# A transformer block on one core: a new prologue and end, and in step 6 the exponentials ahead of q's rounding

## The chip, the cores and the metric

The kernel is one program on 1 core of a Trainium2 chip. Its time is the device time of one execution in microseconds (us). TensorE (PE) multiplies matrices, VectorE (DVE), ScalarE (ACT) and GpSimd (POOL) work elementwise, and SyncE (SP) issues DMAs, as ScalarE does too. Each engine works through its own instructions in order and waits on semaphores.

## The reference

A transformer block for 16 batches of 256 tokens of width 256, with 16 heads of width 16; the condition `c` scales and shifts both layer norms.

```python
def _adaln(x, c, Wss, bss):
    h = (x - mu) * rsqrt(var + 1e-5)
    s, sh = split(silu(c) @ Wss + bss, 2)
    return (1 + s)[:, None] * h + sh[:, None]
h = _adaln(x, t_vec, Wss1, bss1)
q, k, v = heads(h @ Wqkv + bqkv)
scores = q @ k.T / sqrt(16) + attn_mask + attn_bias     # key padding: big_neg
x = x + merge(softmax(scores) @ v) @ Wproj + bproj
h2 = _adaln(x, t_vec, Wss2, bss2)
return x + gelu(h2 @ Wmlp1 + bmlp1) @ Wmlp2 + bmlp2     # exact gelu
```

## The kernel before

Every product is made of three matmuls of fp32r halves (L973 to L975 in `products`: hi by hi, hi by lo, lo by hi), so each operand is split: a rounding to `hi` on ScalarE or VectorE, and a subtraction to `lo` on VectorE (GpSimd for weights).

**Prologue.** SP issues the loads in a fixed order. `load_x(b)` waits for the load of batch b - 1 before it issues (L230), and what is behind it on SP waits too: `load_x(2)`, `load_x(3)` and the first part of W2 stand ahead of the pad rows and of all saves of q and k. TensorE makes the modulation (16 small matmuls, `modulation`), transposes the bias rows and x of batch 0, then makes q, k and v of batch 0, the bias table (`bias_products`), q of batch 1 and k of batch 1 (into `job_x`). q and k of a batch go through DRAM (`qk_parts`): they are saved after their split and come back by `load_rows` into `stack`, 12 loads of 128 KB a batch. For batch 0 SP saves q and k half by half and loads the rows of one half of the heads, ScalarE's queue those of the other. The first scores wait for them.

**Loop over the batches.** Each engine's `batch(b, ...)` has 8 steps `s`, written out by hand, one for a pair of heads. Per step TensorE makes scores of pair `s`, transposes the shifted scores of pair `s - 3` (from step 3 on; before that of the last batch's), and does one further job: attention products, v of batch b + 1 (step 1), x transposes (3), q of batch b + 2 (5), transposes of the output (6), k of batch b + 2 (7). VectorE adds the bias and takes the row maximum of two units a step (`bias_and_max`, L793, two custom instructions and two accumulator reads a unit), GpSimd subtracts the maximum (L350), ScalarE takes the exponential of the transposed pair in two instructions (`exp_unit`, L500). Scores of a pair wait until VectorE is through with the unit that last used their PSUM bank: those of pair 7 for unit 12, those of pair 0 of the next batch for unit 15. q of batch b + 2 is in `job_y`: ScalarE rounds it (`round_q`, L487), VectorE subtracts (`split_q`, L778), and TensorE puts k of batch b + 2 into the same bank only when that is done.

```python
for s in range(PAIRS):            # VectorE
    bias_and_max(b, 2 * s)
    if s == 6 and nxt2:
        split_q(b + 2)
    bias_and_max(b, 2 * s + 1)
```

**End.** In the last two batches parts of the first MLP chunks run in the free places. Behind them ScalarE takes GELU of chunk 0, VectorE rounds it and subtracts (`split_gelu`), and from chunk 1 on the MLP chunks follow one another, bound by TensorE.

## Time and profile before

| | |
|---|---|
| median of 3 runs | 565.64 us (564.46 to 568.21) |
| the profiled execution | 567.36 us |
| its span, first to last instruction | 565.6 us |
| TensorE / VectorE / GpSimd / ScalarE busy | 535.2 / 426.6 / 340.3 / 313.8 us |
| mean granted TensorE clock | 0.970 |
| DMA | 56.05 MB, mean 99 GB/s |

Busy time says which engine has no room; the chain says which work the end waited for; a wait counts only where it lies on that chain. All times of rows are from the start of the span.

### The profile page before, as it was taken

Reading aid. Unit: us, or ns where it says so; the run is one execution under the profiler, and the core shown is the slowest. Engines: PE = TensorE matmul, PEld = TensorE weight load, DVE = VectorE, ACT = ScalarE, POOL = GpSimd, SP = SyncE. Lnnn points to the kernel's source line nnn. Section 1 sums busy time; section 2 is a strip of 40 time slices with the busy share of each in tenths; the row PEclk is TensorE's granted clock in tenths of the full one; section 3 lists DMA queues with packets and bytes.
Section 4 is the critical chain, followed back from the end, with each engine's and each line's share of the span. In section 5 each row is a group of like instructions: output and inputs, shape, how many; then the busy total and the mean of one; then the engine's idle time right before and its main releaser. Section 6 shows DMA issues by size and latency. Waiting matters only on the chain.

```text
span 565.6 us, 19337 instructions
## 1 busy us (share of the span) xinstructions
PE 535.2 (95%) x6408; PEld 472.8 (84%) x6408; DVE 426.6 (75%) x1638; ACT 313.8 (55%) x661; POOL 340.3 (60%) x347
## 2 busy tenths in 40 slices
PE   3689999999999999999999999998999999999998
PEld 3688777877878878787787887778999999999998
DVE  3537588988998998998989888767666567665753
ACT  4223577776777776777778777663234322343240
POOL 3617699898898898889999888861111211112100
PEclk9866699999999999999999999999999999999999
DMA  8494558869767776877976766000000000000101
GB/s 309 153 158 95 112 105 178 145 113 175 151 103 159 154 114 143 176 119 156 189 159 98 149 132 111 6 2 20 19 19 19 19 31 25 19 19 19 37 20 38
DMA packets 38893, 56.05 MB, mean 99 GB/s; under 512 B 4743, under 2 KB 31693, under 8 KB 38861
## 3 DMA queue, kind: packets, MB, share of 16 engines
q1 hardware_dynamic: 37904, 54.05, 45.9%
q10 hardware_dynamic: 956, 1.61, 1.4%
q8 instruction: 16, 0.26, 0.2%
q14 instruction: 17, 0.13, 0.1%
HBM read 34.63 MB, written 20.99 MB: 98 GB/s over the span
## 4 chain that ended last, share of the span: by engine, by line
PE 89%; DVE 6%; issue 3%; DMA 1%; ACT 0%; DVEq 0%; POOL 0%; ACTq 0%; POOLq 0%
PE trans_ps L1040 11%; PE attn_ps L1056 10%; PE scores_ps L1024 10%; PE job_y L973 6%; PE attn_ps L973 5%; PE attn_ps L975 5%; PE attn_ps L974 5%; PE job_y L974 4%; PE job_y L975 4%; PE scores_ps L973 4%; PE scores_ps L975 4%; PE scores_ps L974 4%; PE job_y L982 3%; PE job_x L973 2%; DVE shifted L793 2%
## 5 line engine op out<-in xcount | busy, mean ns | idle before, releaser
L350 POOL TENSOR_TENSOR shifted<-shifted,row_max 128x512 f32<-128x512 f32 x256 | 260.9, 1046 | 43.3 <-DVE row_max L793 42.9
L793 DVE CUSTOM_DVE_ANT_0 shifted<-scores_ps,bias 128x256 f32<-128x256 f32 x512 | 186.3, 420 | 42.8 <-PE scores_ps L1024 38.9
L1040 PE MATMUL trans_ps<-ident,shifted 64*128 64x64 f32 x2048 | 88.9, 227 | 4.1 <-issue 2.2
L345 POOL TENSOR_TENSOR ln_rs<-ln_ve,minus_half 128x2 f32<-128x2 f32 x32 | 22.5, 702 | 115.7 <-DVE ln_ve L671 115.7
L1040 PEld LDWEIGHTS trans_ps<-ident,shifted 64*128 64x128 f32 x2048 | 80.5, 142 | 10.3 <-issue 9.9
L500 ACT ACTIVATE probs_t<-trans_ps 128x512 f32<-128x512 f32 x128 | 69.5, 597 | 30.0 <-PE trans_ps L1040 28.9
L500 ACT ACTIVATE more_probs<-trans_ps 128x512 f32<-128x512 f32 x128 | 69.7, 600 | 23.9 <-PE trans_ps L1040 23.8
L452 ACT ACTIVATE hT<-job_y,mod 128x256 f32<-128x256 f32 x32 | 16.3, 563 | 104.5 <-PE job_y L982 104.5
L1024 PE MATMUL scores_ps<-stack 49*128 49x256 f32 x512 | 65.9, 334 | 4.4 <-DVE row_max L793 3.7
L973 PE MATMUL attn_ps<-w_hi,gelu_hi 128*128 128x256 f32 x240 | 68.2, 284 | 1.1 <-DVE gelu_lo L861 1.1
L974 PE MATMUL attn_ps<-w_lo,gelu_hi 128*128 128x256 f32 x240 | 67.0, 279 | 0.0
L975 PE MATMUL attn_ps<-w_hi,gelu_lo 128*128 128x256 f32 x240 | 66.9, 279 | 0.0
L1024 PEld LDWEIGHTS scores_ps<-stack 49*128 49x128 f32 x512 | 40.4, 189 | 27.2 <-issue 19.4
L973 PE MATMUL scores_ps<-hT_hi,w_hi 128*128 128x256 f32 x176 | 49.6, 282 | 0.0
L975 PE MATMUL scores_ps<-hT_hi,w_lo 128*128 128x256 f32 x176 | 49.5, 281 | 0.0
L974 PE MATMUL scores_ps<-hT_lo,w_hi 128*128 128x256 f32 x176 | 49.5, 281 | 0.0
L973 PEld LDWEIGHTS attn_ps<-w_hi,gelu_hi 128*128 128x128 f32 x240 | 45.1, 188 | 1.3 <-issue 1.3
L974 PEld LDWEIGHTS attn_ps<-w_lo,gelu_hi 128*128 128x128 f32 x240 | 45.1, 188 | 0.0
L975 PEld LDWEIGHTS attn_ps<-w_hi,gelu_lo 128*128 128x128 f32 x240 | 45.1, 188 | 0.0
L861 DVE TENSOR_TENSOR gelu_lo<-shifted,gelu_hi 128x512 fp32r<-128x512 f32 x60 | 41.5, 692 | 2.0
L793 DVE DVE_READ_ACCUMULATOR2_ANT row_max<- 128x1 f32 x512 | 42.3, 83 | 0.0
L937 DVE TENSOR_TENSOR result<-attn_ps,tokens 128x512 f32<-128x512 f32 x15 | 10.4, 691 | 39.1 <-PE attn_ps L975 39.1
(179 smaller groups left out, 1294.6 us busy)
## 6 DMA issues: line engine op xcount, KB each, us to landing
stack<-qk_parts SPq DMA_DIRECT2D x186, 128.0 KB
qk_parts<-qk SPq DMA_DIRECT2D x30, 512.0 KB, 6.0
tokens<-in_x_dram SPq DMA_DIRECT2D x16, 256.0 KB, 5.1
out_dram<-result SPq DMA_DIRECT2D x15, 256.0 KB, 2.1
probs_t<-in_L_cond_Wmlp_dram SPq DMA_DIRECT2D x1, 1024.0 KB, 7.9
result<-in_L_cond_Wmlp_dram SPq DMA_DIRECT2D x4, 256.0 KB, 5.5
stack<-pad_scores SPq DMA_DIRECT2D x64, 4.0 KB
qk_parts<-qk SPq DMA_DIRECT2D x4, 256.0 KB, 2.7
```

The costliest lines, as they stand in the source:

```text
L345: pool.tensor_tensor(ln_rs[:], ln_ve[:], minus_half[:], ALU.pow).then_inc(ln_rstd, 1)
L350: pool.tensor_tensor(s, s, row_max[:, u, :].unsqueeze(2).to_broadcast([P, 2, S]), ALU.subtract).then_inc(shift_done, 1)
L500: act.activation(probs_of_pair[p].rearrange("p j t (q r) -> p (j t q) r", r=P)[:, :, 64 * half:64 * half + 64], trans_ps[half][:].rearrang ...
L793: dve.tensor_tensor_reduce(out=shifted[:, u % 8, qt], in0=scores_ps[SCORE_BANKS[u]][:, qt], in1=bias[:, qt], scale=1.0, scalar=-FLT_MAX, o ...
L861: dve.tensor_tensor(g_lo[:, part], gelu[:, part], g_hi[:, part].bitcast(F32), ALU.subtract).then_inc(gelu_split, 1)
L973: pe.matmul(out, l_hi, r_hi, start=(n == 0 and not begun), stop=False)
L974: pe.matmul(out, l_hi, r_lo, start=False, stop=False)
L975: last = pe.matmul(out, l_lo, r_hi, start=False, stop=(n == len(terms) - 1))
L982: last = pe.transpose(job_y[:, c, t * P:(t + 1) * P], xhat[:, t, c * P:(c + 1) * P], ident[:])
L1024: last = pe.matmul(scores_ps[SCORE_BANKS[2 * p + half]][:, qt], stack[rows, p // 4, 0, p % 4, qt * P:(qt + 1) * P], stack[rows, p // 4, 1, ...
L1040: last = pe.transpose(trans_ps[half][:, k, (2 * kt + qt) * 64:(2 * kt + qt + 1) * 64], shifted[rows, 2 * (p % 4) + k, qt, kt * P:(kt + 1) ...
L1056: last = pe.matmul(attn_ps[32 * k:32 * k + 32, g], v_ones[:, kt, h, :], probs_of_pair[h // 2][:, h % 2, kt], start=(kt == 0), stop=(kt == ...
```

## The change

- Prologue, SP: `load_x(2)` goes behind the pads, `load_x(3)` and `load_w2(0)` behind the row loads of batch 0. SP saves only q of batch 0; ScalarE's queue saves k (`save_first`), half 0 ahead of its evacuation of v, half 1 behind h of batch 1.
- The key padding is loaded second on ScalarE's queue, and GpSimd makes the pad rows ahead of its first power.
- TensorE transposes the bias rows between two halves of the modulation; the modulation's bias and its 1 are added in one pass from PSUM (two instructions), and the q bias is scaled from PSUM.
- The V part of the QKV weights is rounded by ScalarE and subtracted by GpSimd (both were on VectorE).
- k of batch 1 moves from the prologue to step 2 of batch 0, its rounding and split to step 3.
- Step 6 of every batch: ScalarE does the two exponentials first and `round_q` behind them.
- End: ScalarE, not VectorE, rounds GELU of chunk 0; the split of h2 of chunk 1 goes one unit forward in the last batch.

```diff
@@ -210,6 +210,18 @@
...
+        def save_first(eng, t, x0, split):
+            eng.wait_ge(split, t + 1)
+            eng.dma_start(parts[0, x0:x0 + 2, t].rearrange("x d h n -> (d h) x n"),
+                          qk[:, x0:x0 + 2, t].bitcast(F32)).then_inc(first_saved[t], 16)
+        def load_first(eng, half):
+            for t in range(2):
+                eng.wait_ge(first_saved[t], 32)
+                load_rows(eng, 0, t, half)
         def heads_apart(w, c, half):
@@ -239,16 +251,12 @@
...
             sp.dma_start(wproj_raw, w_proj.rearrange("(t p) n -> p t n", p=P)).then_inc(ld_proj, 16)
-            load_x(2)
-            load_x(3)
...
                 sp.dma_start(w2_raw, w_mlp2.rearrange("(t p) n -> p t n", p=P)[:, 2 * n:2 * n + 2]).then_inc(ld_w2, 16)
-            load_w2(0)
@@ -271,9 +279,9 @@
...
-            def load_half(b, t, halves=(0, 1)):
-                for half in halves:
+            def load_half(b, t):
+                for half in range(2):
                     load_rows(sp, b, t, half)
@@ -295,14 +303,12 @@
...
             place_pads(0, 1)
-            for j in range(2):
-                for x0, split in ((Q_LO, q_split), (K_HI, k_split)):
-                    sp.wait_ge(split, j + 1)
-                    sp.dma_start(parts[0, x0:x0 + 2, j].rearrange("x d h n -> (d h) x n"),
-                                 qk[:, x0:x0 + 2, j].bitcast(F32)).then_inc(first_saved[j], 16)
+            load_x(2)
             for t in range(2):
-                sp.wait_ge(first_saved[t], 32)
-                load_half(0, t, halves=(0,))
+                save_first(sp, t, Q_LO, q_split)
+            load_first(sp, 0)
+            load_x(3)
+            load_w2(0)
             load_x(4)
@@ -355,16 +361,20 @@
...
+            pool.memset(pad_rows[:, 0], 1.0).then_inc(pad_rows_ready, 1)
+            pool.wait_ge(ld_pad, 16)
+            pool.tensor_scalar(pad_rows[:, 1], pad_keys[:], PAD_SCORE, None, ALU.mult).then_inc(pad_rows_ready, 1)
             rstd(0)
...
                                    heads_apart(wqkv_hi, *part).bitcast(F32), ALU.subtract).then_inc(wqkv_split, 1)
-            pool.memset(pad_rows[:, 0], 1.0).then_inc(pad_rows_ready, 1)
-            pool.wait_ge(ld_pad, 16)
-            pool.tensor_scalar(pad_rows[:, 1], pad_keys[:], PAD_SCORE, None, ALU.mult).then_inc(pad_rows_ready, 1)
             rstd(1)
+            pool.wait_ge(wqkv_rounded, 5)
+            v = slice(2 * H, 3 * H)
+            pool.tensor_tensor(wqkv_lo[:, :, v], wqkv_raw[:, :, v], wqkv_hi[:, :, v].bitcast(F32),
+                               ALU.subtract).then_inc(wqkv_split, 1)
             for n in range(8):
@@ -424,6 +434,7 @@
...
             act.dma_start(cnd, cond).then_inc(ld_cond, 16)
+            act.dma_start(pad_keys[:], key_padding).then_inc(ld_pad, 16)
             for dst, src in ((qk_rows, b_qkv[0:2 * H]), (bias_rows[0:2], b_qkv[2 * H:3 * H]), (bias_rows[2:6], b_ss1),
@@ -431,7 +442,6 @@
...
             act.activation(sigmoid_den[:], job_x[:, :, 0:B], ACT.Exp, scale=-1.0).then_inc(cond_exp, 1)
-            act.dma_start(pad_keys[:], key_padding).then_inc(ld_pad, 16)
@@ -521,6 +531,7 @@
...
                 act.activation(heads_apart(wqkv_hi, *part), heads_mixed(wqkv_raw, *part), ACT.Copy).then_inc(wqkv_rounded, 1)
+            act.activation(wqkv_hi[:, :, 2 * H:3 * H], wqkv_raw[:, :, 2 * H:3 * H], ACT.Copy).then_inc(wqkv_rounded, 1)
             act.dma_start(wss_raw[1], w_ss2.rearrange("(t p) n -> p t n", p=P)).then_inc(ld_wss2, 16)
@@ -536,13 +547,13 @@
...
                     normalize_x(1, 1)
+            save_first(act, 0, K_HI, k_split)
+            evacuate_v(0, job_x, 0)
+            scale_high(1)
+            save_first(act, 1, K_HI, k_split)
             act.wait_ge(ld_proj, 16)
             round_weights(wproj_raw, wproj_hi[:])
-            evacuate_v(0, job_x, 0)
-            for t in range(2):
-                act.wait_ge(first_saved[t], 32)
-                load_rows(act, 0, t, 1)
-            scale_high(1)
+            load_first(act, 1)
             act.wait_ge(consts_ready, 1)
@@ -563,6 +574,12 @@
...
+            def round_gelu(j):
+                act.wait_ge(gelu_ready, 2 * j + 2)
+                act.wait_ge(attended, 2 * B)
+                act.activation(gelu_hi[:, 2 * j:2 * j + 2], gelu[:, 2 * j:2 * j + 2], ACT.Copy).then_inc(gelu_rounded, 1)
             def save_up(j):
@@ -573,7 +590,7 @@
...
                 for s in range(PAIRS):
-                    if s == 0 and nxt:
+                    if s == (0 if k_ps is job_y else 3) and nxt:
                         round_k(b + 1, k_ps)
@@ -588,8 +605,6 @@
...
                         install_v(b, odd)
-                    if s == 6 and nxt2:
-                        round_q(b + 2)
                     if chunk is not None and (chunk, s) in ((0, 6), (1, 0), (1, 2), (1, 6)):
@@ -597,6 +612,8 @@
...
                             exp_unit(b - 1, s + 5, half)
+                    if s == 6 and nxt2:
+                        round_q(b + 2)
                     if s == 7 and nxt3:
@@ -629,8 +646,12 @@
...
             evacuate_attn(B - 1, 1)
+            round_gelu(0)
+            round_gelu(1)
             gelu_part(0, 2)
+            round_gelu(2)
             gelu_part(0, 3)
+            round_gelu(3)
             gelu_part(1, 0)
@@ -713,33 +734,24 @@
...
-            dve.wait_ge(ld_qkv, 16)
-            dve.tensor_scalar(wqkv_raw[:, :, 0:H], wqkv_raw[:, :, 0:H], SCALE, None, ALU.mult).then_inc(wq_scaled, 1)
             dve.wait_ge(ld_rows, 16 * 5)
...
                             qk_rows.rearrange("t (m h d) -> t m h d", d=D, h=2)).then_inc(qk_rows_ready, 1)
-            def split_wv():
-                v = slice(2 * H, 3 * H)
-                dve.tensor_copy(wqkv_hi[:, :, v], wqkv_raw[:, :, v]).then_inc(wqkv_rounded, 1)
-                dve.wait_ge(wqkv_rounded, 5)
-                dve.tensor_tensor(wqkv_lo[:, :, v], wqkv_raw[:, :, v], wqkv_hi[:, :, v].bitcast(F32),
-                                  ALU.subtract).then_inc(wqkv_split, 1)
+            dve.wait_ge(ld_qkv, 16)
+            dve.tensor_scalar(wqkv_raw[:, :, 0:H], wqkv_raw[:, :, 0:H], SCALE, None, ALU.mult).then_inc(wq_scaled, 1)
             dve.wait_ge(cols_transposed, 1)
-            dve.tensor_copy(bias_cols[:], scores_ps[2][:, 0, 0:22]).then_inc(cols_ready, 1)
-            dve.wait_ge(cols_ready, 1)
-            dve.tensor_scalar(bias_cols[:, 0:2], bias_cols[:, 0:2], SCALE, None, ALU.mult).then_inc(bq_scaled, 1)
+            dve.tensor_copy(bias_cols[:, 2:22], scores_ps[2][:, 0, 2:22]).then_inc(cols_ready, 1)
+            dve.tensor_scalar(bias_cols[:, 0:2], scores_ps[2][:, 0, 0:2], SCALE, None, ALU.mult).then_inc(cols_ready, 1)
+            dve.wait_ge(cols_ready, 2)
...
                 dve.wait_ge(mod_products, layer + 1)
-                m = slice(4 * layer, 4 * layer + 4)
-                dve.tensor_tensor(mod[:, m], attn_ps[:, layer, 0:4 * B].rearrange("p (m b) -> p m b", b=B),
-                                  b_ss_col[:, m].unsqueeze(2).to_broadcast([P, 4, B]), ALU.add).then_inc(mod_sum, 1)
-                dve.wait_ge(mod_sum, layer + 1)
-                scales = mod[:, 4 * layer:4 * layer + CT]
-                dve.tensor_scalar(scales, scales, 1.0, None, ALU.add).then_inc(mod_ready, 1)
+                sums = attn_ps[:, layer, 0:4 * B].rearrange("p (m b) -> p m b", b=B)
+                for m, plus in ((slice(4 * layer, 4 * layer + CT), 1.0), (slice(4 * layer + CT, 4 * layer + 2 * CT), 0.0)):
+                    ps = sums[:, m.start - 4 * layer:m.stop - 4 * layer]
+                    dve.scalar_tensor_tensor(mod[:, m], ps, plus, b_ss_col[:, m].unsqueeze(2).to_broadcast([P, CT, B]),
+                                             ALU.add, ALU.add).then_inc(mod_ready, 1)
@@ -753,7 +765,7 @@
...
                 dve.wait_ge(x_transposed, 1)
-                dve.wait_ge(mod_ready, 1)
+                dve.wait_ge(mod_ready, 2)
                 for t in range(CT):
@@ -838,11 +850,10 @@
...
                     shift_of(1)
-            split_wv()
             dve.wait_ge(ld_bias, 16 * 4)
             dve.tensor_tensor(bias[:], mask_raw[:], bias[:], ALU.add).then_inc(bias_ready, 1)
+            split_scaled(1)
             add_qkv_bias(0, 0, 4, qk_bias_products)
-            split_scaled(1)
             dve.wait_ge(x_loaded, 48)
@@ -856,7 +867,8 @@
...
                 part = slice(2 * j, 2 * j + 2)
-                dve.tensor_copy(g_hi[:, part], gelu[:, part]).then_inc(gelu_rounded, 1)
+                if not (isinstance(c, int) and c == 0):
+                    dve.tensor_copy(g_hi[:, part], gelu[:, part]).then_inc(gelu_rounded, 1)
                 dve.wait_ge(gelu_rounded, 4 * c + j + 1)
@@ -871,8 +883,10 @@
...
                         split_q(b + 2)
+                    if s == 6 and chunk == 1:
+                        split_h2(1)
                     bias_and_max(b, 2 * s + 1)
-                    if s == 0 and nxt:
+                    if s == (0 if k_ps is job_y else 3) and nxt:
                         split_k(b + 1, k_ps)
@@ -902,8 +916,6 @@
...
                         first_residual(b - 2)
-                    if s == 6 and chunk == 1:
-                        split_h2(1)
                     if s == 7 and prev:
@@ -1001,7 +1013,9 @@
...
             def v_tiles(b, ps):
-                if ps is job_y:
+                if isinstance(b, int) and b == 1:
+                    pe.wait_ge(q_split, 4)
+                elif ps is job_y:
                     pe.wait_ge(k_split, 2 * b + 2)
@@ -1094,22 +1108,24 @@
...
-            def modulation(layer, loaded):
+            def modulation(layer, loaded, m0=0, m1=4):
                 pe.wait_ge(loaded, 16)
-                for m in range(4):
+                for m in range(m0, m1):
                     for c in range(CT):
...
                                          siluT[:, c], start=(c == 0), stop=(c == CT - 1))
-                last.then_inc(mod_products, 1)
+                if m1 == 4:
+                    last.then_inc(mod_products, 1)
             pe.wait_ge(siluT_ready, 1)
-            modulation(0, ld_wss1)
-            transpose_x(0)
+            modulation(0, ld_wss1, m1=2)
             pe.wait_ge(ld_rows, 16 * 5)
...
             pe.transpose(scores_ps[2][:, 0, 4:22], bias_rows, ident[0:18, 0:18]).then_inc(cols_transposed, 1)
+            modulation(0, ld_wss1, m0=2)
+            transpose_x(0)
@@ -1128,11 +1144,9 @@
...
             pe.wait_ge(shift_split, 1)
-            pe.wait_ge(mod_sum, 1)
+            pe.wait_ge(mod_ready, 2)
             bias_products(0, 4, qk_bias_products)
             q_tiles(1)
-            pe.wait_ge(v_evacuated, 1)
-            k_tiles(1, job_x)
             pe.wait_ge(consts_ready, 1)
@@ -1176,10 +1190,13 @@
...
                         v_tiles(b + 1, job_y)
+                    if s == 2 and not prev:
+                        pe.wait_ge(v_evacuated, 1)
+                        k_tiles(1, job_x)
                     if s == 2 and prev2:
...
                     if s == 4 and not prev:
-                        pe.wait_ge(mod_sum, 2)
+                        pe.wait_ge(mod_ready, 4)
                         bias_products(4, 6, v_bias_products)
@@ -1206,7 +1223,7 @@
...
             batch(0, prev=False, prev2=False)
-            pe.wait_ge(mod_sum, 2)
+            pe.wait_ge(mod_ready, 4)
             pe.wait_ge(qkv_bias_ready, 2)
```

## Rows read from the trace of the kernel before

**Rows 1.** The page, parts 1, 2 and 4: busy time, clock by slices, chain.
```profile
PE 535.2 (95%) x6408; PEld 472.8 (84%) x6408; DVE 426.6 (75%) x1638; ACT 313.8 (55%) x661; POOL 340.3 (60%) x347
...
PEclk9866699999999999999999999999999999999999
...
PE 89%; DVE 6%; issue 3%; DMA 1%; ACT 0%; DVEq 0%; POOL 0%; ACTq 0%; POOLq 0%
```

**Rows 2.** Timeline of TensorE, 180 to 204: start, duration (us), operation, [idle before, releaser].
```profile
181.70 0.66 PE L1040 MATMUL trans_ps<-ident,shifted 64*128 64x64 f32 x16
...
183.02 0.51 PE L1024 MATMUL scores_ps<-stack 49*128 49x256 f32 x4 [0.16 <-DVE row_max L793]
...
184.23 0.39 PE L973 MATMUL job_y<-hT_hi,wqkv_hi 128*128 128x256 f32 x1
...
185.87 0.50 PE L1024 MATMUL scores_ps<-stack 49*128 49x256 f32 x4
...
192.16 0.66 PE L1040 MATMUL trans_ps<-ident,shifted 64*128 64x64 f32 x16
...
203.37 0.50 PE L1024 MATMUL scores_ps<-stack 49*128 49x256 f32 x4 [0.16 <-DVE row_max L793]
```

**Rows 3.** Timeline of ScalarE, 180 to 203.
```profile
181.68 0.84 ACT L487 ACTIVATE qk<-job_y,qkv_bias 128x256 fp32r<-128x256 f32 x2 [0.63 <-PE job_y L975]
182.41 1.08 ACT L500 ACTIVATE probs_t<-trans_ps 128x512 f32<-128x512 f32 x2
...
192.86 1.09 ACT L500 ACTIVATE more_probs<-trans_ps 128x512 f32<-128x512 f32 x2 [0.34 <-PE trans_ps L1040]
```

**Rows 4.** Timeline of VectorE, 180 to 203.
```profile
182.45 0.42 DVE L793 CUSTOM_DVE_ANT_0 shifted<-scores_ps,bias 128x256 f32<-128x256 f32 x1
...
182.79 0.87 DVE L778 SCALAR_TENSOR_TENSOR qk<-job_y,qkv_bias,qk 128x256 fp32r<-128x256 f32 x2
...
185.29 0.42 DVE L793 CUSTOM_DVE_ANT_0 shifted<-scores_ps,bias 128x256 f32<-128x256 f32 x1
```

**Rows 5.** Timeline of TensorE in the prologue.
```profile
11.49 0.27 PE L1112 MATMUL scores_ps<-ident,attn_t 18*128 18x18 f32 x1
...
16.19 0.55 PE L973 MATMUL scores_ps<-hT_hi,wqkv_hi 128*128 128x256 f32 x1 [4.43 <-DVE hT_lo L763]
...
24.67 0.39 PE L973 MATMUL job_x<-wqkv_hi,hT_hi 128*128 128x256 f32 x1 [3.02 <-DVE wqkv_lo L726]
...
34.11 0.58 PE L973 MATMUL job_y<-hT_hi,wqkv_hi 128*128 128x256 f32 x1 [1.31 <-DVE hT_lo L700]
...
39.33 0.50 PE L1024 MATMUL scores_ps<-stack 49*128 49x256 f32 x4
```

**Rows 6.** Timelines of GpSimd and VectorE in the prologue.
```profile
5.24 0.71 POOL L345 TENSOR_TENSOR ln_rs<-ln_ve,minus_half 128x2 f32<-128x2 f32 x1 [3.72 <-DVE ln_ve L671]
...
12.78 0.91 DVE L742 TENSOR_SCALAR mod<-mod 128x32 f32<-128x32 f32 x1
13.79 0.99 DVE L758 TENSOR_SCALAR hT<-job_y,mod 128x256 f32<-128x256 f32 x2
```

**Rows 7.** Timeline of SP's DMA queue, 0 to 30.
```profile
9.66 7.75 SPq L231 DMA_DIRECT2D tokens<-in_x_dram  x2
...
23.65 2.02 SPq L301 DMA_DIRECT2D qk_parts<-qk  x4
26.70 2.73 SPq L210 DMA_DIRECT2D stack<-qk_parts  x6
```

**Rows 8.** DMA issues, 0 to 76 us: count, KB each, us to landing.
```profile
pad_keys<-in_mask_BxS_bf_dram ACTq DMA_DIRECT2D x1, 4.0 KB, 5.4
```

**Rows 9.** Busy time in a stretch; last: clock, DMA share, GB/s.
```profile
34.00:36.00 2.00, 1.89 (x9) 1.89 (x10) 1.13 (x6) 0.00 (x0) 0.65 (x1) 0.50 1.06 145
```

**Rows 10.** Waits of TensorE: us in total, times, longest.
```profile
PE job_y L973 <- DVE hT_lo L693: 1.8, 2, 1.5
...
PE attn_ps L973 <- DVE gelu_lo L861: 1.1, 1, 1.1
```

More of the change, by code:

```diff
@@ L166, in build_block @@
         cond_exp, cond_chain = sem("cond_exp"), sem("cond_chain")
-        cond_transposed, siluT_ready, mod_products, mod_sum, mod_ready = (sem(n) for n in (
-            "cond_transposed", "siluT_ready", "mod_products", "mod_sum", "mod_ready"))
+        cond_transposed, siluT_ready, mod_products, mod_ready = (sem(n) for n in (
+            "cond_transposed", "siluT_ready", "mod_products", "mod_ready"))
         wq_scaled, wqkv_rounded, wqkv_split = sem("wq_scaled"), sem("wqkv_rounded"), sem("wqkv_split")
@@ L172, in build_block @@
         ones_placed = sem("ones_placed")
-        bias_ready, bq_scaled = sem("bias_ready"), sem("bq_scaled")
+        bias_ready = sem("bias_ready")
         ln_stats, ln_moments, ln_var_eps, ln_rstd, ln_shift, xhat_ready = (sem(n) for n in (
```

## Prediction

> **What bounds the kernel now.** I read the page first. TensorE is busy for 535.2 of 565.6 us and the chain that ended last lies on it for 89%, VectorE having 6% [rows 1]. Whatever makes TensorE wait is therefore paid in full, and what the other engines win is worth only the TensorE wait that it ends. The clock line of the page shows the one stretch where TensorE is slow while busy: slices 2 to 5, 14 to 71 us, at 0.8, 0.6, 0.6, 0.6, and nines from there on [rows 1]. So the kernel has three parts: a prologue up to the first scores at 39.33 us [rows 5], the loop over the batches, and an MLP part in which TensorE never waits. The change touches the first, one step of each batch, and the seam between the second and the third. Then I laid the timelines of TensorE, ScalarE and VectorE beside each other for steps 6 and 7 of a batch in the middle [rows 2 to 4], and last the prologue [rows 5 to 9] and the seam [rows 10].
>
> **Step 6, the term that decides.** What the reader is to see in [rows 2 to 4] is how tight the two steps are. TensorE transposes pair 3 from 181.70. ScalarE rounds q at 181.68, in a pause, and begins the two exponentials at 182.41. That is 0.71 us behind the start of the transposes. At 192.16 the transposes are followed by exponentials at 192.86, 0.70 us later, on a ScalarE that had idled 0.34 us for them [rows 2, 3]. So 0.70 us is what transposes take to release ScalarE, and at 181.70 the rounding costs the exponentials nothing: put first, they would still start at 182.41. The change gains nothing there, and the rounding goes from the pause to behind them. Two exponentials are 1.09 us with the next instruction able to start 0.97 us on (taken as 1.0), so the rounding starts at about 183.4, takes 0.84 [rows 3] and ends at 184.25. In the trace it ends at 182.52: 1.7 us later.
>
> Who waits? VectorE's program holds the subtraction of q (L778) between unit 12 and unit 13 of bias and maximum, and its place is not changed. Unit 12 ends at 182.87, the subtraction starts at 182.79, with no wait [rows 4]. After the change it must wait until about 184.32 (184.25 and 0.07 for the signal): 1.53 us later. Behind it on VectorE stand units 13, 14 and 15; the last custom instruction starts at 185.29 and its end with its accumulator read is near 185.72 [rows 4]. TensorE's next scores need unit 15, and start at 185.87 [rows 2], 0.15 us behind that end; the same 0.15 lies between unit 12's end (182.87) and the scores at 183.02, which the trace does put down to VectorE [rows 2]. So the scores of the next batch have no slack over VectorE, and the 1.53 us reach them whole. On the way the K products (184.23) wait for the subtraction too, whose 0.87 us would end at 185.19, 0.85 of a microsecond more than the trace has [rows 2, 4]; this is contained in the 1.53. Nothing later in the batch gives it back, since TensorE is full there. The price is 1.5 us in each batch that has a batch two further on, 14 of the 16. In the first of them the clock is low and the K products take longer (24 such matmuls take 5.2 us from 34.11 to 39.33, so 12 take 2.6, against 1.64 us from 184.23 to 185.87 [rows 2, 5]), which covers some 0.9 of it. Sum: 13 x 1.53 + 0.6 = +20.5 us. Bounds: 16 us if 0.3 us of small waits elsewhere vanish per batch; nothing in the rows makes it more than 22, but for the clock.
>
> **The prologue.** The modulation sums become two instructions that read PSUM, in place of a sum and a second pass (0.91 us at 12.78), and the bias columns are transposed between two halves of the modulation. TensorE's jobs there are the same and end at 11.76; h of batch 0 can follow them at 12.0 instead of 13.79 [rows 5, 6], so the first q products start at 14.4, not 16.19: 1.8 us. The Trainium skill (SBUF — State Buffer, Who interferes with whom) says that VectorE and GpSimd exclude each other on a shared port pair; GpSimd's subtractions ran beside that 0.91 us pass, and by this rule the new instructions, with PSUM as a source, are free of it. That bears on how the 1.8 us arises and not on its size.
>
> The V weights are split by ScalarE and GpSimd, not behind VectorE's splits. TensorE waited 3.02 us for it up to 24.67 [rows 5]. GpSimd gets to it at about 16.6, before the q and k products end at 19.9 (14.4 and the 5.46 us from 16.19 to 21.65, where the wait began), so the whole wait goes, 24.67 becoming 19.9. The 1.31 us wait for h before 34.11 goes too, as the h subtraction no longer stands behind the bias sums [rows 5]. With the clock as it was, q of batch 1 then ends near 30.7: 19.9, and the 14.66 us from 24.67 to 39.33, less the 1.31 and less the 2.6 of K of batch 1. Those K products no longer stand ahead of the first scores but in step 2 of batch 0, where TensorE waited for VectorE; I take 1.1 us of them as hidden there (bounds 0 and 2.6): 1.5 us stay.
>
> Next is what becomes late: the stack. SP issued x(2) and then sat 7.75 us over x(2) and x(3), saved q and k from 23.65 and issued the row loads from 26.70 [rows 7]. Now x(2) goes behind the pads, x(3) and w2 behind the loads, and q saves go as each half is ready. The K saves stand on ScalarE's queue: the first behind its last rounding, which I put at 20.7 (all of this runs 1.8 us ahead of the trace), the second behind the V evacuation and h of batch 1, which need TensorE's jobs of 19.9 to 23.4: about 24.5. With the 3 us from first save to first load that the trace has [rows 7], the loads of half 0 start at 23.5 from SP and 25 from ScalarE, those of half 1 at 27 to 28. 12 loads of 128 KB at 145 GB/s, the rate of 34 to 36 us [rows 9], are 10.8 us; half 0 is in at 30 to 31.5, half 1 at about 35 to 38, before the scores of pair 4 ask at about 42. First scores at 31.0, then, against 39.33: 8.3 us, and 6.8 us after the 1.5 of K. Bounds: 4 us, if the loads begin no earlier than 25.5 or if VectorE, whose statistics of x(3) now wait for a load issued at 28.4 behind the rows (landing near 36), holds TensorE for 2 us; 10 us if the clock is up in part of it. The pads move ahead of GpSimd's first power, which started at 5.24 [rows 6]. The pad mask took 5.4 us to land when it was issued beside the large loads [rows 8]; issued at about 1.2 it is there by 6.6 at the latest, which with its scaling is some 2 us on VectorE's first chain. Cover: the loads beside it are then only beginning, so I take nothing. The mask puts the five small row loads behind it some 0.3 us back, and they are asked for halfway through the modulation: nothing either.
>
> **The seam.** The second MLP half's h split moves ahead of unit 13: TensorE waited 1.5 us for it [rows 10], and the one unit taken from in front of it is 0.7 us. Rounding GELU on ScalarE takes four casts from VectorE, but ScalarE's queue must place them between its GELUs; TensorE waited 1.1 us there [rows 10], and I find 0.7 us of it gone. Bounds 0 and 1.5 each way; taken -1.4.
>
> **Sum.** On the profiled execution of 567.36 us (span 565.6 and 1.8 around it): 567.4 + 20.5 - 6.8 - 1.4 = 579.7. The median of the three runs, 565.64, is 1.7 below that execution; the same +12.3 on it gives 577.9. The runs spread over 0.7%, so 1% is about what can be told from no change.
>
> **Rivals.** *The clock comes up early* (not slower by over 1%). Slices 3 to 5 at 0.6 mean some 30 us at 1.2 GHz instead of 2.4 [rows 1]; 34 to 36 us shows 0.50 with TensorE busy for 1.89 of 2.00 us [rows 9]. About 20 of the 30 lie behind the first scores. If the gapless prologue brings 2.4 GHz sooner and keeps it through batch 0, work there takes 1.64/2.6 of its time and some 7 us come back: 571. It decides from 6.6 us on. For it: the 3 us wait before 24.67 is gone. Against it: the level stayed low through long stretches without any wait. Chance 0.10. The Trainium skill (TensorE: Matmul & The Clock Gate, Part 1) says that activity releases the throttle, which is this rival's ground.
>
> *No delay in the loop* (faster): if q's rounding were not late for VectorE, only the gains stay, 565.6 - 8.2 = 557.4. It needs exponentials that start by 180.9, ahead of the transposes that feed them, or VectorE behind schedule by 1.5 us at unit 12; neither is in the rows. Chance 0.10, a third of it for partial forms that end between 560 and 571.
>
> *The clock falls in the loop.* The light stretch from 181.7 to 184.2 grows by 0.9 us of waiting before the K products and 0.7 behind them. If TensorE drops to 1.2 GHz there for some 4 us of work in 12 batches, that is 2 us each: 602. All those slices showed 9 [rows 1]. Chance 0.08.
>
> *The prologue gives little*, as its new first scores wait for the rows: 36 us instead of 31 makes 583. Chance 0.12.
>
> **How the numbers follow.** The forecast, 574 to 582, has 0.60, with 577.9 as its middle. 566 to 588 takes in the early clock and the poor prologue. Faster by over 1% (below 560) has the rest of the second rival, 0.07, and 0.02 for it together with the first: 0.09. Within 1%: 0.13, the first rival and those partial forms. Slower: 0.78, the forecast and the other two, less that 0.02.
>
> **What would show it.** Right: VectorE idle about 1.4 us ahead of L778 once per batch, waiting for ScalarE; the K products and the next scores waiting for VectorE; a batch of 21.9 us instead of 20.35 (from 183.02 to 203.37) [rows 2]; first scores at 30 to 32 us; nothing but a shift from the MLP on. Wrong: exponentials of pair 3 that start over 0.2 us sooner behind the transposes, a batch still of 20.4 us, or a clock line without its sixes.

## The result, and the profile after

The changed kernel takes 583.14 us (median of 4 runs, 581.73 to 584.22) against 565.05 us (4 runs, 563.78 to 568.21): a ratio of 1.030, 95% interval 1.026 to 1.033. The change costs 18 us. That is slower, as forecast. It lies 5 us above the 577.9 in the middle of the forecast, 1 us outside the 574 to 582 that had the chance of 0.60, and inside the wider 566 to 588.

The profiled execution took 583.13 us, span 581.3, so 15.7 us more than the profiled span of before. The profiled execution of before was itself 2.3 us above its median here (567.36 against 565.05), which is the rest of the 18.1.

The page, parts 1, 2 and 4, beside [rows 1]:

```profile
PE 534.5 (92%) x6408; PEld 470.8 (81%) x6408; DVE 421.7 (73%) x1632; ACT 318.2 (55%) x666; POOL 341.4 (59%) x348
...
PEclk9967998999999999999999899999999999999999
...
PE 81%; DVE 5%; issue 5%; ACT 5%; DMA 2%; ACTq 1%; DVEq 0%
```

TensorE has the same work (534.5 us, 535.2 before) in a longer span, so the 15.7 us are waiting. On the chain it fell from 89% to 81%, and ScalarE, which had 0%, has 5%. Of the digits 8, 6, 6, 6 a 6 and a 7 are left, and two slices inside the loop (87 to 102 and 320 to 334 us) show an 8 where there were nines.

The waits of TensorE (us in total, times, longest), beside [rows 10]:

```profile
PE job_y L985 <- DVE qk L790: 14.1, 14, 1.0
PE scores_ps L1038 <- DVE row_max L805: 6.8, 21, 0.6
PE scores_ps L1038 <- DMA stack<-qk_parts: 5.8, 1, 5.8
PE scores_ps L985 <- DVE hT_lo L775: 2.4, 1, 2.4
PE job_y L994 <- ACT shifted L574: 0.8, 1, 0.8
```

In the first line the K products wait for the subtraction of q, once in each of 14 batches. Before, TensorE had waited for that subtraction once in the whole span, for 0.3 us.

Steps 6 and 7 of a batch, timeline of TensorE, beside [rows 2] (the transposes that were at 181.70 are at 183.57):

```profile
183.57 0.66 PE L1054 MATMUL trans_ps<-ident,shifted 64*128 64x64 f32 x16
...
184.88 0.50 PE L1038 MATMUL scores_ps<-stack 49*128 49x256 f32 x4 [0.16 <-DVE row_max L805]
...
187.19 0.39 PE L985 MATMUL job_y<-hT_hi,wqkv_hi 128*128 128x256 f32 x1 [1.02 <-DVE qk L790]
...
189.34 0.50 PE L1038 MATMUL scores_ps<-stack 49*128 49x256 f32 x4 [0.47 <-DVE row_max L805]
```

ScalarE in the same stretch, beside [rows 3]:

```profile
184.26 1.09 ACT L510 ACTIVATE probs_t<-trans_ps 128x512 f32<-128x512 f32 x2 [1.36 <-PE trans_ps L1054]
185.24 0.84 ACT L497 ACTIVATE qk<-job_y,qkv_bias 128x256 fp32r<-128x256 f32 x2
```

VectorE, beside [rows 4]:

```profile
184.31 0.42 DVE L805 CUSTOM_DVE_ANT_0 shifted<-scores_ps,bias 128x256 f32<-128x256 f32 x1
...
186.26 0.88 DVE L790 SCALAR_TENSOR_TENSOR qk<-job_y,qkv_bias,qk 128x256 fp32r<-128x256 f32 x2 [1.52 <-ACT qk L497]
...
188.77 0.42 DVE L805 CUSTOM_DVE_ANT_0 shifted<-scores_ps,bias 128x256 f32<-128x256 f32 x1
```

Lay the three beside each other. The exponentials start 0.69 us behind the transposes, as before (0.71). ScalarE now idles 1.36 us for them where it used to round. The rounding follows at 185.24, VectorE stands idle for 1.52 us behind unit 12, and units 13 to 15 end that much later. TensorE waits 1.02 us ahead of the K products and 0.47 ahead of the next scores. From 184.88 to 189.34 are 4.46 us; before it was 2.85 (183.02 to 185.87), so the step grew by 1.61.

The prologue, TensorE, beside [rows 5]:

```profile
14.90 0.55 PE L985 MATMUL scores_ps<-hT_hi,wqkv_hi 128*128 128x256 f32 x1 [2.44 <-DVE hT_lo L775]
...
20.01 0.29 PE L985 MATMUL job_x<-wqkv_hi,hT_hi 128*128 128x256 f32 x1
...
24.46 0.36 PE L985 MATMUL job_y<-hT_hi,wqkv_hi 128*128 128x256 f32 x1
...
31.91 0.80 PE L1038 MATMUL scores_ps<-stack 49*128 49x256 f32 x4 [5.78 <-DMA stack<-qk_parts]
```

The queues of SP and ScalarE, beside [rows 7]:

```profile
17.57 3.93 SPq L216 DMA_DIRECT2D qk_parts<-qk  x2
22.45 6.30 SPq L210 DMA_DIRECT2D stack<-qk_parts  x6
```
```profile
22.20 0.40 ACTq L216 DMA_DIRECT2D qk_parts<-qk  x1
22.67 0.46 ACTq L210 DMA_DIRECT2D stack<-qk_parts  x1
```

TensorE had finished all its prologue work by 26.1 and stood for 5.8 us until the rows were there.

Laid over the whole span by the first scores of each batch, the profiles give (us; the third column is what had been lost or won by then):

| first scores of batch | before | after | difference |
|---|---|---|---|
| 0 | 39.33 | 31.91 | -7.4 |
| 1 | 64.28 | 57.08 | -7.2 |
| 2 | 84.14 | 77.79 | -6.4 |
| 4 | 124.82 | 122.56 | -2.3 |
| 6 | 165.52 | 167.37 | +1.9 |
| 8 | 206.22 | 211.31 | +5.1 |
| 10 | 246.92 | 256.14 | +9.2 |
| 12 | 287.44 | 299.89 | +12.5 |
| 14 | 327.94 | 344.44 | +16.5 |
| 15 | 348.62 | 365.14 | +16.5 |
| end of the span | 565.6 | 581.3 | +15.7 |

The gain of the prologue is complete at once and the loop consumes it. But the loss is not the same in every batch: four of the twelve batches from 2 to 13 lost 1.61 or 1.62, the other eight 1.8 to 2.3. The windows of one of the first kind and the two behind it (last columns: clock, DMA share, GB/s) show what differs:

```profile
189.34:211.31 21.97, 20.01 (x297) 16.20 (x298) 18.34 (x84) 14.87 (x31) 18.16 (x19) 1.00 0.69 132
211.31:233.72 22.41, 20.94 (x298) 17.08 (x298) 18.76 (x86) 14.67 (x30) 18.61 (x19) 0.95 0.70 133
233.72:256.14 22.42, 20.47 (x297) 16.66 (x297) 18.01 (x83) 15.27 (x31) 17.70 (x19) 0.97 0.64 126
```

Finer windows at the border of the second and the third, and TensorE's rows there:

```profile
229.50:231.30 1.80, 0.78 (x17) 0.64 (x17) 1.12 (x3) 1.67 (x5) 1.51 (x2) 1.00 0.01 2
231.30:234.60 3.30, 3.30 (x22) 3.08 (x23) 3.00 (x16) 1.49 (x4) 2.78 (x3) 0.52 0.83 151
```
```profile
231.11 0.39 PE L985 MATMUL job_y<-hT_hi,wqkv_hi 128*128 128x256 f32 x1 [1.02 <-DVE qk L790]
...
232.52 0.41 PE L986 MATMUL job_y<-hT_lo,wqkv_hi 128*128 128x256 f32 x1
...
233.72 0.79 PE L1038 MATMUL scores_ps<-stack 49*128 49x256 f32 x4
```

The clock falls from 2.4 to 1.2 GHz as the K products begin, behind a stretch in which TensorE was busy for 0.78 of 1.80 us, and comes back some 3.4 us later. This happens four times in the loop (from about 98.3, 142.7, 231.4 and 320.2), each time in step 7, and costs 3.5 us together: batches 2 to 13 lost 22.85, of which 12 x 1.61 is 19.3.

### The profile page after: what moved, and what is told of

Read it like the earlier page. It is cut to its first block, busy times and chain, and to the rows that moved or that the text cites. A ratio compares the mean times of both kernels' runs of the same rounds, so it can differ in the third digit from the quotient of the medians.

```text
span 581.3 us, 19345 instructions
## 1 busy us (share of the span) xinstructions
PE 534.5 (92%) x6408; PEld 470.8 (81%) x6408; DVE 421.7 (73%) x1632; ACT 318.2 (55%) x666; POOL 341.4 (59%) x348
## 4 chain that ended last, share of the span: by engine, by line
PE 81%; DVE 5%; issue 5%; ACT 5%; DMA 2%; ACTq 1%; DVEq 0%
PE trans_ps L1054 10%; PE attn_ps L1070 10%; PE scores_ps L1038 9%; PE job_y L985 5%; PE attn_ps L985 5%; PE attn_ps L987 5%; PE attn_ps L986 5%; PE scores_ps L985 4%; PE scores_ps L987 4%; PE scores_ps L986 4%; PE job_y L987 4%; PE job_y L986 4%; DVE shifted L805 3%; PE job_y L994 3%; PE job_x L985 2%
## 5 line engine op out<-in xcount | busy, mean ns | idle before, releaser
L985 PE MATMUL job_y<-hT_hi,wqkv_hi 128*128 128x256 f32 x116 | 38.1, 329 | 14.1 <-DVE qk L790 14.1
L790 DVE SCALAR_TENSOR_TENSOR qk<-job_y,qkv_bias,qk 128x256 fp32r<-128x256 f32 x58 | 25.3, 478 | 25.4 <-ACT qk L497 25.4
```

The costliest lines, as they stand in the source:

```text
L790: dve.scalar_tensor_tensor(qk[:, lo, t], ps[:, t], qkv_bias[:, first_col + t, bass.ds(b, 1)], qk[:, hi, t].bitcast(F32), ALU.add, ALU.subt ...
L985: pe.matmul(out, l_hi, r_hi, start=(n == 0 and not begun), stop=False)
```

## Experiments

**What the order costs and what the rest is worth.** The changed kernel with the old order in step 6, and the old kernel with the new order alone.

```diff
 # e1_q_first: the changed kernel
+                    if s == 6 and nxt2:
+                        round_q(b + 2)
...
                             exp_unit(b - 1, s + 5, half)
-                    if s == 6 and nxt2:
-                        round_q(b + 2)
```

> The changed kernel with only step 6 undone: ScalarE rounds q ahead of the two exponentials again, prologue and end stay new. Theory A (the 1.61 us that each batch gains between its scores of pair 7 and those of the next batch's pair 0 comes from this order alone): batches 2 to 13 back to 20.3 to 20.4 us, no clock below 1.00 in them, time 565.05 less the 7.2 us of the prologue and 0.8 of the end, 557. Rival B (part of the loss is in the new prologue's phase, for instance loads of the stack that now come in another rhythm): batches stay at 21 us or more, time 565 to 575.

Measured: 559.65 us, ratio to before 0.989 (0.984 to 0.995), span 557.2. Every batch from 2 to 9 takes 20.35 to 20.41 us at a clock of 1.00. The same stretch as above, of this kernel's TensorE:

```profile
195.75 0.50 PE L1038 MATMUL scores_ps<-stack 49*128 49x256 f32 x4 [0.16 <-DVE row_max L805]
...
198.60 0.50 PE L1038 MATMUL scores_ps<-stack 49*128 49x256 f32 x4
```

2.85 us again, with no wait ahead of the K products. So two lines of order separate a kernel of 583.1 us from one of 559.7: 18 us lost against before, or 7 won (the kernel before had 566.98 beside this run).

> The kernel before with only the order of step 6 changed. Theory A: 13 batches at 1.61 us, 0.6 to 1.6 for the first, and the clock dips that the changed kernel shows in half its batches (0.43 us in eight of them, 3.5 us): 565.05 + 22 to 26 = 587 to 591. Rival B (the loss needs the new prologue): under 575. Rival C (the dips belong to the phase that the new prologue gives): no granted clock under 0.99 from batch 2 on, 586 to 587.

The edit is the same pair of lines, moved the other way in the kernel before. Measured: 592.3 us, ratio 1.046 (1.040 to 1.051), span 590.6. Undisturbed batches take 21.96, 1.61 more, and the clock falls again in step 7, at about 64.2, 129.0, 217.8 and 306.5 us. Its waits are the same pair:

```profile
173.70 0.39 PE L973 MATMUL job_y<-hT_hi,wqkv_hi 128*128 128x256 f32 x1 [1.03 <-DVE qk L778]
...
175.85 0.50 PE L1024 MATMUL scores_ps<-stack 49*128 49x256 f32 x4 [0.46 <-DVE row_max L793]
```

Of the loss of 25.0 us in spans (565.6 to 590.6), batches 2 to 13 have 22.1: twelve late roundings at 1.61, 19.3, and 2.8 for the three falls of the clock among them. The other 2.9 us were lost up to the first scores of batch 2, with the late roundings of batches 0 and 1 and the first fall, and nothing from batch 14 on.

**Is it VectorE's queue that carries the delay to the scores?** The changed kernel with the subtraction behind unit 13.

```diff
-                    if s == 6 and nxt2:
-                        split_q(b + 2)
                     if s == 6 and chunk == 1:
                         split_h2(1)
                     bias_and_max(b, 2 * s + 1)
+                    if s == 6 and nxt2:
+                        split_q(b + 2)
```

> The changed kernel with VectorE's subtraction of q moved one unit back, behind bias and maximum of unit 13. Theory A (VectorE stands idle 1.5 us with unit 13 ready behind the waiting subtraction): VectorE's wait shrinks to 0.8 us; its own part of the delay falls from 1.61 to 0.92 us, and then the K products, which wait for the subtraction as before (1.0 us), set the delay at about 1.1: 0.5 us less per batch, 13 batches, 576 to 577. Rival D (the delay is that of the K products through their PSUM bank alone): no batch gets shorter, 583. Rival E (only VectorE's queue matters): 0.7 us less per batch, 574.

Measured: 580.8 us, ratio 1.026 (1.019 to 1.031), span 577.8. Undisturbed batches take 21.36, 1.01 more than 20.35. VectorE's wait shrank from 1.52 to 0.84, since one unit runs in it. TensorE:

```profile
162.90 0.39 PE L985 MATMUL job_y<-hT_hi,wqkv_hi 128*128 128x256 f32 x1 [1.03 <-DVE qk L790]
...
164.50 0.50 PE L1038 MATMUL scores_ps<-stack 49*128 49x256 f32 x4
```

The wait ahead of the K products stays at 1.03, the one ahead of the scores is gone. The delay has two ways to TensorE, then: the bank of K, and units 13 to 15 for the next scores. The run came out 4 us above its expectation, which took the changed kernel's 583 less 0.5 a batch, and so kept its four falls of the clock at 3.5 us. In batches 2 to 13 the clock fell five times, and each fall cost 1.5 us here (the two batches that share the fall at 184.3 take 22.58 and 21.69, together 1.55 more than twice 21.36), 7.5 in all: there is no wait ahead of the next scores that could absorb a part.

**Between the two exponentials.** The changed kernel with the rounding after the first.

```diff
                             exp_unit(b, s - 3, half)
+                            if s == 6 and half == 0 and nxt2:
+                                round_q(b + 2)
                         elif prev:
                             exp_unit(b - 1, s + 5, half)
-                    if s == 6 and nxt2:
-                        round_q(b + 2)
```

> The changed kernel with q's rounding between the two exponentials of step 6: half the delay for q, and the second exponential 0.73 us later. Theory A (the delay of a batch is the delay of the rounding, microsecond for microsecond): VectorE waits about 1.0 us for it, a batch without a clock dip takes 20.36 + 1.1 = 21.5 us. Rival F (the second exponential, now late, holds the transposes of pair 4 and those the K products): 21.5 or more too, but with TensorE's wait ahead of the transposes, on ScalarE, and not ahead of the K products. Time 575 to 578, with dips in part of the batches.

Measured: 573.62 us, ratio 1.013 (1.007 to 1.018), span 572.7; batches 2 to 9 take 21.47 or 21.48, 1.13 more, and the clock does not fall in the loop. ScalarE's second exponential, and TensorE:

```profile
181.63 0.61 ACT L510 ACTIVATE probs_t<-trans_ps 128x512 f32<-128x512 f32 x1
```
```profile
182.33 0.71 PE L1054 MATMUL trans_ps<-ident,shifted 64*128 64x64 f32 x16 [0.79 <-issue]
...
185.01 0.51 PE L1038 MATMUL scores_ps<-stack 49*128 49x256 f32 x4 [0.35 <-DVE row_max L805]
```

The subtraction still waits, 1.04 us, but now the transposes of the next pair wait for 0.79 us, and behind those the K products find their bank free. The trace names no releaser for that wait ("issue"); the program has the transposes wait there for the exponentials, and the late second one ends at 182.24, 0.09 ahead of them. The place of the wait moved; the sum of 1.14 is the loss of a batch.

**Does the clock fall by chance?** Two runs for the clock batch by batch.

> The changed kernel once more, for its clock batch by batch. Theory A (the clock's dips belong to the pattern of waits in step 7 and fall by chance of phase): again 6 to 10 of the 13 batches with the late rounding show 0.94 to 0.98 and 22.2 to 22.6 us, the others 1.00 and 21.97, though not the same ones. Rival B (a passing disturbance of that one execution): no dips, every batch 21.97, time near 579.5. Rival C: the very same batches dip, so that the program's own place in time sets them.

> The version with q's rounding between the two exponentials once more, for its clock batch by batch. Theory A (dips need TensorE's waits in step 7 ahead of the K products): none again, batches of 21.48, clock 1.00. Rival B (their absence was luck): some batches at 0.94 to 0.98 and 21.9 to 22.1 us.

The changed kernel again: 582.88 us, falls at about 97.1, 141.5, 230.2 and 319.0 us, in the very batches of the first trace; its undisturbed batches take 21.96. The version with the rounding between: 573.43 us, all batches at 1.00 from the second on, as in its first run. So in two traces of each version the falls repeat with the program; they look neither like a passing disturbance nor drawn anew in each run. Which of the batches is hit is not explained: the waits are the same in all.

**The prologue, part by part,** each undone in the version with q first.

> e1 with the DMA order of the prologue undone: x(2), x(3) and the first part of W2 ahead of the pads on SP, all saves of batch 0 on SP; the compute part of the new prologue stays. Theory A (the gain of the prologue hangs on when the row loads can start): saves start near 23.6 us and row loads near 26.7 as in the kernel before, first scores at 36 to 37 us instead of 31.3, time 4 to 5 us above e1, 564. Rival B (the compute part makes the gain, and the loads are a side matter): first scores within 1.5 us of e1.

The edit puts `load_x(2)`, `load_x(3)` and `load_w2(0)` back to their old places on SP, and the K saves too. Measured: 563.28 us, ratio to before 0.995 (0.991 to 0.998), span 561.9. SP and then TensorE:

```profile
10.12 7.82 SPq L243 DMA_DIRECT2D tokens<-in_x_dram  x2
...
27.22 2.88 SPq L210 DMA_DIRECT2D stack<-qk_parts  x6
```
```profile
35.68 0.80 PE L1038 MATMUL scores_ps<-stack 49*128 49x256 f32 x4 [9.21 <-DMA stack<-qk_parts]
```

The row loads begin at 27.2 instead of 21.9, and the first scores come 4.4 us later than the 31.26 of the version with q first. The order of the DMAs is about half of what the prologue wins: 4.4 of the 8.1 us from 39.33 to 31.26.

> e1 with the V weights rounded and subtracted by VectorE behind the first q and k splits, as before. TensorE stands idle 6.1 us before the first scores in e1. Theory A (ScalarE's queue carries the delay: the second save of k stands there behind the V evacuation, and ScalarE's row loads behind that): V products end some 3 us later, the save and the loads go 3 us later, first scores at 33 to 34.5, time 2 to 3 us above e1. Rival B (the idle 6.1 us absorb it, as the row loads already fill the DMA engines): first scores within 0.7 us of e1, equal time.

The edit gives rounding and subtraction of the V weights back to VectorE. Measured: 562.40 us, ratio 0.994 (0.990 to 0.997), span 558.8. TensorE:

```profile
22.69 0.58 PE L985 MATMUL job_x<-wqkv_hi,hT_hi 128*128 128x256 f32 x1 [4.07 <-DVE wqkv_lo L851]
...
34.29 0.51 PE L1038 MATMUL scores_ps<-stack 49*128 49x256 f32 x4
```

The V products wait 4.07 us and the first scores come 3.0 later, though TensorE had 6 us to spare there: the V evacuation stands ahead of the second K save on ScalarE's queue, and so delays the rows. Batch 0 gives 2.7 us back (23.21 us instead of 25.92), and batch 1, with the clock at 0.92 and not 1.00, loses 1.4 of them again (20.64 instead of 19.22).

> e1 with the K products of batch 1 back in the prologue, where TensorE now stands 5.8 us idle before the first scores and waits for the loads of the stack. Theory A (those loads set the first scores, not TensorE): the first scores stay at 31.9 us, batch 0 loses the K products (1.4 us at the high clock level, 2.6 at the low one), time 1.5 to 2.5 us below e1: 555. Rival B (moving them to step 2 was free or better, since they fill a wait there): equal to e1 within 0.5 us.

```diff
-                    if s == 2 and not prev:
-                        pe.wait_ge(v_evacuated, 1)
-                        k_tiles(1, job_x)
...
+            pe.wait_ge(v_evacuated, 1)
+            k_tiles(1, job_x)
```

Measured: 558.01 us, ratio to before 0.986 (0.980 to 0.991), span 555.6, 1.6 below the version with q first. Its first scores start at 31.21 us, against 31.26, and its batch 0 takes 24.47 us instead of 25.92. Once more, for the comparison below:

> The version with q's rounding in front and K of batch 1 in the prologue once more, for a comparison on one chip: 558, first scores at 31.2 behind a wait of some 4.4 us for the rows.

558.38 us, ratio 0.990 (0.985 to 0.995). The K products fit into the 6.1 us for which TensorE stood before the first scores; moved to batch 0 they cost time. This is the version to keep: it beats the kernel before by 1.0 to 1.4%.

> The version with q's rounding in front and K of batch 1 in the prologue, and besides the row loads of half t = 0 issued on both queues before the saves of half t = 1. Theory A (TensorE's wait for the rows ahead of the first scores is a matter of order on the queues): half 0 alone has 768 KB, which at the some 148 GB/s of these transfers is 5.2 us; asked for from about 22, it is in by 28, so the first scores start at about 28 instead of 31.2; the later half is asked for by the scores of pair 4, some 9 us behind, and is in by then: time 2 to 3 us below the version without the change of order, near 555. Rival: the transfers as a whole set the time, half 1 lands later than before and the scores of pair 4 wait for it, or the clock stays low by as much longer: time within 1 us of the version without it.

```diff
             for t in range(2):
                 save_first(sp, t, Q_LO, q_split)
-            load_first(sp, 0)
+                sp.wait_ge(first_saved[t], 32)
+                load_rows(sp, 0, t, 0)
...
             scale_high(1)
+            act.wait_ge(first_saved[0], 32)
+            load_rows(act, 0, 0, 1)
             save_first(act, 1, K_HI, k_split)
```

Measured beside it: 560.19 us (ratio to before 0.993, 0.990 to 0.997) against 558.38, so nothing won and perhaps 1.8 us lost. The gain of theory A did not come; the rival had set less than 1 us. SP:

```profile
22.46 3.11 SPq L210 DMA_DIRECT2D stack<-qk_parts  x3
25.61 0.43 SPq L216 DMA_DIRECT2D qk_parts<-qk  x1
31.65 1.24 SPq L210 DMA_DIRECT2D stack<-qk_parts  x3
```

The wait for the saves of half 0 keeps the save of half 1 until 25.61 and its loads until 31.65. The first scores come at 30.60, only 0.2 earlier, and batch 0 takes 28.8 us instead of 25.0, with three waits of 1.0 to 1.7 us of the scores for VectorE where there had been one of 1.1. The clock of batch 0 is 0.59, against 0.63; how the loss divides between waits and clock was not tried.

**The seam.**

> e1 with the seam undone: VectorE rounds all GELU chunks, the h2 split of chunk 1 behind unit 13. Forecast of the prediction 1.4 us, the changed kernel's trace shows 0.8: from the first scores of batch 15 to the end of the span 0.8 us more than e1, time equal to e1 within the noise. Rival: ScalarE's extra roundings cost as much as they give, 0 us in the same stretch.

The edit drops the four `round_gelu`, gives their casts back to VectorE and puts `split_h2(1)` back. Measured: 560.44 us, ratio 0.990 (0.984 to 0.995), against 559.65 with the new seam. Two of its waits of TensorE:

```profile
PE job_y L980 <- DVE hT_lo L710: 1.8, 2, 1.5
PE attn_ps L980 <- DVE gelu_lo L868: 1.1, 1, 1.1
```

From the first scores of batch 15 to the first product of W2 are 37.86 us, as before, and 37.01 with the new seam: 0.85 us is what it is worth. To the end of the span the old seam takes 1.5 us more, not the 0.8 expected, but the other 0.6 comes in its very last microsecond, where the clock shows 0.82.

## Why the prediction was right, and where it was off

**Step 6** was right in place, way and nearly in size. The exponentials did not move forward, the rounding came 1.7 us later against the transposes, and VectorE idled 1.52 (forecast about 1.4) behind unit 12. The step grew by 1.61 us, forecast 1.53. The text's 0.85 for TensorE's wait ahead of the K products is 0.96 by its own rows (185.19 less 184.23), and 1.02 was measured; no term hangs on it. From the first scores of batch 1 to those of batch 14 the loss was 23.7 us, of which 3.5 is the clock's, so 20.2 stands against the 20.5 of the sum. That they lie so close is in part luck: the 20.2 has only 13 of the 14 batches, each 0.08 us dearer than forecast, and in batch 1 the clock that came up sooner gave 0.75 us back. The three experiments with the order (undone, alone, in between) and the one with the subtraction show it; the rival without a delay in the loop is refuted.

**The clock's fall in the loop** was held apart as a rival with a chance of 0.08 and a price of 24 us, and its share in the forecast was nothing. It is real, in the place that the rival names, but four times and not twelve, and a fall costs 0.88 us (3.5 over 4) instead of 2: work that fills 3.4 us at half the clock loses 1.7 at most, and the wait ahead of the next scores, 0.47 us elsewhere, is gone where the clock falls (233.72 above). Where that wait does not exist, with the subtraction behind unit 13, a fall costs 1.5. This is the term that was mis-sized most, 0 against 3.5 us. The digits of [rows 1] were no argument against it, since the waits that it goes with were not in that trace. The Trainium skill (TensorE: Matmul & The Clock Gate, A second HAM failure mode: psum-queue depth-cycling) says that brief idling between groups of matmuls can make the clock swing between its two levels. The trace of after agrees, with 0.52 behind a stretch of waits; that of the version with the rounding in between, with waits of 0.79 and 0.35 us in each batch and 1.00 from batch 2 on, shows that brief waits alone do not do it.

**The prologue** came out at 7.2 us up to batch 1, forecast 6.8, by a partly different way. The V products' wait went as forecast (20.01, forecast 19.9). But the matmuls follow each other at 0.21 us until 19.7 and at 0.12 from there, so that q of batch 1 ended at 26.1 and not near 30.7: "with the clock as it was" failed. It gained nothing, since the rows had become the bound alone: first scores at 31.91, forecast 31.0, where the text had the two nearly level. The loads began at 22.45 and 22.67, a little before the 23.5 and 25 of the forecast, and SP alone took 6.30 us to issue its six. The K products were put at 2.6 us won ahead of the first scores and 1.5 lost in batch 0. The 1.5 was right (25.92 against 24.47 us in the experiment above), the 2.6 was not: the first scores came no sooner without them (31.26 against 31.21), so moving K won nothing and cost 1.5. That the prologue's total still came out near the forecast is two errors that cancel, the rows and the clock having been better than assumed and K worse.

**The early clock** (rival, 571) came in part. The last low stretch of the clock ends at 57.4 us instead of 66.3, and up to there it is low for some 17 us in all instead of 34. Over 42 to 56 us it is 0.80 in place of 0.64, and batch 1's first step is shorter by 0.75 us. The 7 us that the rival wanted did not come in batch 0, which is as long as before (25.17 against 24.95 us). In the version with q first the clock is 1.00 from 42 us on, and batch 0 takes 25.92 us all the same, since the scores of batch 1 wait 3.35 us for their rows.

But the clock has a larger part in the comparison with the kernel before than one pair of traces shows. The 43 executions of the kernel before beside the experiments lie between 559.4 and 570.8 us, and their mean granted clocks between 0.988 and 0.964: on the whole, the lower the clock, the longer the time. The profiled one, 567.36 us at 0.970, is longer than 28 of them. At 0.984 or 0.985 six of them took 561.8 us in the mean; at 0.985 two of the version with q first took 559.6, and at 0.984 or 0.985 three of the one with K in the prologue took 557.6. So at a like clock 2.2 and 4.2 us of the 7.3 and 9.0 between the medians are left. The rest goes with a higher mean clock, and in the traces without a fall in the loop what is low lies ahead of 66.3 us, but for 1 us at the end of one. Whether the new prologue brings that about, and so how much of its 7.2 us is the order of its work, no run separates.

**The seam** was put at 1.4 and gave 0.8. The two waits of [rows 10] (1.5 and 1.1) are gone, but a new one of 0.84 came, the transposes of x for a later chunk waiting for ScalarE's GELU (L994 in the waits above): the price of the four roundings in ScalarE's queue. In the experiment with the old seam that wait is not there. The text saw it as a discount on one wait and left out that it could fall elsewhere.

**The sum**: 20.2 + 3.5 - 7.2 - 0.8 = 15.7, the difference of the spans, where the text had 20.5 - 6.8 - 1.4 = 12.3. What remains to 583.14 is that the profiled execution of after lies at its median and that of before 1.7 to 2.3 above its own. The rival *the prologue gives little* had named 583, nearly the time measured, but it asked for first scores at 36 us and they came at 31.91: the number agrees by chance.

**Open.** Why the clock falls in step 7 of batches 2, 4, 8 and 12 and not of the others, with the same waits, and why never with the rounding in between. In the three versions whose clock falls, the falls lie 44.4, 64.8 or 88.8 us apart (to 0.2), which looks like something periodic that the batches meet now and then; no run tests it. Whether the pad mask's place or the modulation's new form has a part of its own in the 7.2 us was not tried alone. The modulation's pass of 0.91 us became two of 0.29 together, from PSUM, beside GpSimd's subtractions of the weights both times; but q began at 14.90 and not at 14.4, since the bias transposes, now between the halves of the modulation, waited 0.76 us for VectorE's arrangement of the bias rows, a wait that was not in the sum.

## What to carry to other kernels

Where an instruction in a pause feeds a second engine that feeds the bound, its place is priced by who stands behind the receiver, not by the engine that it runs on: 0.84 us of ScalarE, moved by one place, cost 1.6 us a batch. Read three engines' timelines side by side and look for the slack of the last one (here 0.15 us, none). A wait added to a stretch in which TensorE is already light should carry a price for its clock, as an open bound if not as a term. And once a prologue waits for a transfer, give TensorE work there rather than take it away.

## What the runs showed of the hardware

- The clock fell in the same batches in two traces of the same kernel, at 97.1 and 98.3, 141.5 and 142.7, 230.2 and 231.4, 319.0 and 320.2 us. Each fall lasted 3.4 us. It cost 0.88 us where a wait behind it took part of it up, and 1.5 where none did.
- Executions of one kernel differ in their mean granted clock: 43 of the kernel before, from 559.4 us at 0.988 to 570.8 at 0.964.
- In the trace of after, matmuls of 256 columns follow each other at 0.21 us up to 19.7 us. That is the pace behind 231.4 us, in the stretch recorded at 0.52 (0.12 just before the fall), though the clock of 14 to 28 us stands in the record as 1.00:

```profile
14.00:28.00 14.00, 11.23 (x76) 11.05 (x76) 7.28 (x24) 4.63 (x10) 9.99 (x13) 1.00 0.67 171
28.00:42.00 14.00, 10.09 (x52) 9.13 (x52) 6.18 (x30) 3.04 (x6) 4.59 (x5) 0.63 0.82 159
42.00:56.00 14.00, 12.13 (x137) 10.84 (x137) 10.53 (x53) 8.69 (x18) 11.55 (x13) 0.80 0.53 109
```

In this trace the distance of the matmuls is the safer sign at the start of a span.
- Issuing three row loads took SP 3.11 us and 1.24 us in the same kernel; six took 6.30, 4.83 and 2.88 us in three kernels (after, q first, and the one with the old order of loads). The count of the issues alone does not give their time.
